# Convolution, attention, convolution and MLP in fp32 on one core: longer loop bodies, later transposes of the maxima, reordered evictions, one residual copy

### Which function is being tuned?

```python
# layer 0: 8 heads of 48, N = 2304 tokens
local = batchnorm(depthwise_conv7x7(x))
qkv = layernorm(x_tokens) @ qkv_w.T + qkv_b
q = q + layernorm(local_tokens)                 # per head
attn = softmax(q @ k.T * 48 ** -0.5)
y = x + (attn @ v) @ proj_w.T + proj_b
# layer 1
z = layernorm(depthwise_conv7x7(y) + dw_b)
z = gelu(z @ w1 + b1)
nx = norm_over_space(z) / (mean_over_channels(norm_over_space(z)) + 1e-6)
out = y + (grn_g * z * nx + grn_b + z) @ w2 + b2
```

### What does the change do?

Conv, norm, qkv and attend get longer bodies or none: convolutions loop over 18 groups instead of 3, attend over ten heads instead of two, qkv, project and norm are written out. In attend the turn of a half of the maxima stands four steps behind its fold instead of one, for PE and for ACT's copy. The first head's 42 units go round three bank pairs, `ps_m` and the two halves of `ps_s`, and its first two scores wait for all 42 reduces. Only the padding rows are cleared, by seven memsets on DVE and four on POOL. In qkv, SP loads the first x chunk and the first half of l before parameters and weights, the weights are split within the first chunk, and ACT's and DVE's evictions are interleaved tile by tile with the normalisation; PE's channel transposes of x move ahead of the tokens of l. `y_conv` is gone: c1 reads `y` itself, per image, in pieces of 288 bytes.

```diff
@@ conv_stage
-    LAST = PG // 3 - 1
+    TURN = 18
+    FULL_TURNS = (PG - 3) // TURN
+    REST = 3 + FULL_TURNS * TURN
...
+        src_v = (src.rearrange("(g c) s b n -> g (c s) b n", c=PC) if len(src.shape) == 4 else
+                 src.rearrange("b (g c) (s n) -> g (c s) b n", c=PC, s=PS))
...
-            with eng.Fori(1, LAST) as i:
-                for k in range(3):
-                    body(i * 3 + k, k)
-            for k in range(3):
-                body(LAST * 3 + k, k)
+            with eng.Fori(0, FULL_TURNS) as i:
+                for k in range(TURN):
+                    body(i * TURN + 3 + k, k % 3)
+            for g in range(REST, PG):
+                body(g, g % 3)
@@ qkv_stage
-            if nb > 1:
-                with eng.Fori(1, nb) as i:
-                    for j in range(NCH):
-                        body(i * NCH + j, j)
+            for it in range(NCH, S):
+                body(it, it % NCH)
...
+            sp.dma_start(xc[:, 0], cols(xs, 0)).then_inc(x_in, 16)
             local_half(0)
+            sp.dma_start(gam[:], ...)
...
@@ qkv_stage, vector
+                if begins:
+                    statistics(it * 2)
+                if ends:
+                    v_low(s, j, 0)
+                if begins:
+                    inverse(it * 2)
+                    normal(0, j, 0)
+                if ends:
+                    v_low(s, j, 1)
...
+                if it == 0:
+                    for n, (hi_w, lo_w, raw) in enumerate(((wv_hi, wv_lo, wv_raw), (wqk_hi, wqk_lo, wqk_raw))):
+                        dve.wait_ge(w_split, n + 1)
...
+                if ends:
+                    k_low(s, j, 0)
+                if begins:
+                    inverse(it * 2 + 1)
+                    normal(1, j, 0)
...
@@ attend_stage
-            if NHEAD > 2:
-                with eng.Fori(0, (NHEAD - 2) // 2) as i:
-                    body(i * 2 + 1, 1, main=True, prev=True, nxt=True)
-                    body(i * 2 + 2, 0, main=True, prev=True, nxt=True)
+            with eng.Fori(0, (NHEAD - 2) // TURN) as i:
+                for j in range(1, TURN + 1):
+                    body(i * TURN + j, j % 2, main=True, prev=True, nxt=True)
...
+        def max_bank(h, u):
+
+            if isinstance(h, int) and h == 0 and u < AHEAD and u % 3:
+                return ps_s[:, u % 3 - 1, :, 0:CHUNK]
+            return ps_m[:, :, 0:CHUNK]
...
+            for g in range(2):
+                pool.memset(f32(k_lo[32:64, g]), 0.0).then_inc(made_k_lo, 1)
+                pool.memset(f32(k_lo[96:128, g]), 0.0).then_inc(made_k_lo, 1)
...
-                    if nxt and n == FOLD_0_AT + 1:
+                    if nxt and n == FOLD_0_AT + TURN_LAG:
                         turn(h + 1, 1 - par, 0)
-                    if main and n == FOLD_1_AT + 1:
+                    if main and n == FOLD_1_AT + TURN_LAG:
                         turn(h, par, 1)
...
+                held = u - 3 if isinstance(h, int) and h == 0 and u < AHEAD else u - 1
+                at_least(pe, mx_red[held % 2], h * HALF + held // 2 + 1)
...
+                if isinstance(h, int) and h == 0 and n < 2:
+                    for odd in range(2):
+                        pe.wait_ge(mx_red[odd], AHEAD // 2)
@@ project_stage
-                    if s % 3 == 2:
-                        at_least(sp, conv_stored, n * CT * 16)
-                        for t in range(CT):
-                            sp.dma_start(y_conv[t * P:(t + 1) * P, n % 2 * HALF_S:(n % 2 + 1) * HALF_S, n // 2],
-                                         yt[:, n % 2, t].rearrange("p (s n) -> p s n", n=RUN)).then_inc(conv_stored, 16)
...
-        conv_stage(nc, "c1", cmask, y_conv, a["taps1"], a["affine1"], local1)
+        conv_stage(nc, "c1", cmask, y, a["taps1"], a["affine1"], local1)
```

More of the change, by code:

```diff
@@ L74, in half_pieces @@
     return ((HALF_S, PS, WB),) if n % 2 else ((0, EARLY_S, 0), (EARLY_S, HALF_S, WB))
-def segments(total, edges):
-    cuts = sorted({0, total, *[e for e in edges if 0 < e < total]})
-    return list(zip(cuts[:-1], cuts[1:]))
 def at_least(eng, sem, count):
@@ L470, in body @@
                 k, m = j % 2, (j + 1) % 2
[L471 removed]
+                begins, turns, ends = now(it), earlier(it, 1), earlier(it, 2)
+                if ends:
+                    v_high(s, j, 0)
+                if begins:
                     deviation(it * 2)
[L473 to L481 removed]
+                if ends:
+                    v_high(s, j, 1)
+                    v_high(s, j, 2)
+                if turns:
                     at_least(act, lo_made, (n - 1) * CT)
@@ L745, in attend_stage @@
     FOLD_1_AT = MAX_FROM + 1
+    TURN_LAG = 4
+    MADE = 7
+    TURN = 10
+    AHEAD = STEPS - MAX_FROM
+    assert (NHEAD - 2) % TURN == 0 and TURN % 2 == 0
     HALF = STEPS // 2
@@ L841, in load @@
                 b, h = g // HEADS, g % HEADS
-                if not first:
+                if first:
+                    sp.wait_ge(made_dve, MADE)
+                else:
                     sp.wait_ge(q_k_hi_in, g * 64)
@@ L847, in load @@
                     sp.dma_start(f32(q[first_row:first_row + HD, g % 2]), src[b, h]).then_inc(q_k_hi_in, 16)
-                if not first:
+                if first:
+                    sp.wait_ge(made_k_lo, 4)
+                else:
                     sp.wait_ge(k_lo_in, g * 32)
@@ L944, in _ @@
             dve.memset(f32(v[:, :, :, ROW:ROW + 1]), 1.0).then_inc(made_dve, 1)
-            dve.memset(f32(q[:]), 0.0).then_inc(made_dve, 1)
-            dve.memset(f32(k_hi[:]), 1.0).then_inc(made_dve, 1)
-            dve.memset(f32(k_lo[:]), 0.0).then_inc(made_dve, 1)
+            for g in range(2):
+                dve.memset(f32(q[32:64, g]), 0.0).then_inc(made_dve, 1)
+                dve.memset(f32(k_hi[32:64, g]), 1.0).then_inc(made_dve, 1)
+                dve.memset(f32(k_hi[96:128, g]), 1.0).then_inc(made_dve, 1)
             def lo_of(h, par, n):
@@ L1003, in _ @@
             pe.wait_ge(made_pool, 3)
[L1004 removed]
+            pe.wait_ge(made_dve, MADE)
+            pe.wait_ge(made_k_lo, 4)
             free = [None]
@@ L1088, in _, with project_stage @@
             bodies(body, pe)
-def project_stage(nc, ident, o, w_in, v_bias, p_bias, x, y, y_conv, nb=B):
+def project_stage(nc, ident, o, w_in, v_bias, p_bias, x, y, nb=B):
     S = nb * NCH
@@ L1191, in image @@
-            def image(i, first=False):
-                for j in range(NCH):
-                    lows(i * NCH + j, j)
-                    if j > 0:
-                        sums(i, j - 1)
-                    elif not first:
-                        sums(i - 1, NCH - 1)
-            image(0, first=True)
-            image(1)
-            with dve.Fori(2, nb) as i:
-                image(i)
-            sums(nb - 1, NCH - 1)
+            for it in range(S + 1):
+                if it < S:
+                    for t in range(CT):
+                        dve.wait_ge(hi_made, it * CT + t + 1)
+                        dve.scalar_tensor_tensor(out=o_lo[:, it % 2, t], in0=ps_t[:, t, 0:CHUNK], scalar=vb[:, t:t + 1],
+                                                 in1=f32(o_hi[:, it % 2, t]), op0=ALU.add,
+                                                 op1=ALU.subtract).then_inc(lo_made, 1)
+                if it >= 1:
+                    s = it - 1
+                    at_least(dve, stored, (s - 1) * 16)
+                    dve.wait_ge(res_in, (s + 1) * 16)
+                    for t in range(CT):
+                        dve.wait_ge(y_done, s * CT + t + 1)
+                        dve.scalar_tensor_tensor(out=yt[:, s % 2, t], in0=ps_y[:, t, 0:CHUNK], scalar=pb[:, t:t + 1],
+                                                 in1=res[:, s % 3, t], op0=ALU.add, op1=ALU.add).then_inc(y_made, 1)
@@ L1227, in _ @@
             turn(0, 0)
-            turn(1, 1)
-            mul(0, 0)
-            with pe.Fori(1, S // 2) as i:
-                turn(i * 2, 0)
-                mul(i * 2 - 1, 1)
-                turn(i * 2 + 1, 1)
-                mul(i * 2, 0)
-            mul(S - 1, 1)
+            for it in range(1, S):
+                turn(it, it % 2)
+                mul(it - 1, (it - 1) % 2)
+            mul(S - 1, (S - 1) % 2)
 def mlp_stage(nc, ident, ones, n1, w1_src, w2_src, b1, grn_g, grn_b, b2, y, out, nb=B):
```

205 lines of the change are left out of this document (101 added, 104 removed).

### What did one profiled run look like?

One profiled execution on the slowest core, in us unless ns is written; L12 is line 12 of the kernel. 1 busy time (PEld: TensorE's weight loads), 2 busy tenths in 40 slices (PEclk: granted clock), 3 DMA queues, 4 the chain that ended last, 5 costly groups with the idle time before them and its releaser, 6 DMA issues. The chain is left out here.

```text
span 6358.9 us, 101253 instructions
## 1 busy us (share of the span) xinstructions
PE 5634.9 (89%) x31248; PEld 5316.8 (84%) x31248; DVE 4063.4 (64%) x6118; ACT 3689.2 (58%) x5612; POOL 2452.6 (39%) x1215
## 2 busy tenths in 40 slices
PE   8868885999999999999999999999867876999999
PEld 7867873998889898989898998889867866898888
DVE  7755554777767676776677777777436765545445
ACT  3334441787778777877787887778712334343333
POOL 5522220555555555555555555555403530000000
PEclk9989996999999999999999999999989998999999
DMA  3356554112121212121211212121194355111111
GB/s 105 109 141 198 186 182 104 27 28 50 28 50 28 50 28 50 28 44 34 43 35 27 50 28 50 28 50 28 45 258 135 110 132 162 42 38 53 34 46 45
DMA packets 533855, 462.26 MB, mean 73 GB/s; under 512 B 326432, under 2 KB 514528, under 8 KB 524000
## 3 DMA queue, kind: packets, MB, share of 16 engines
q1 hardware_dynamic: 455392, 441.55, 27.3%
q10 hardware_dynamic: 77952, 14.47, 1.3%
HBM read 266.88 MB, written 188.74 MB: 72 GB/s over the span
## 5 line engine op out<-in xcount | busy, mean ns | idle before, releaser
L879 POOL TENSOR_TENSOR a_e_lo<-a_e_full,a_e_hi 128x768 fp32r<-128x768 f32 x864 | 1910.3, 2211 | 1661.4 <-ACT a_e_hi L889 1596.5
L960 DVE TENSOR_REDUCE a_mx_part<-a_ps_m 128x2 f32<-128x768 f32 x1728 | 1655.0, 958 | 1006.0 <-PE a_ps_m L1019 915.8
L924 ACT ACTIVATE a_e_full<-a_ps_s 128x768 f32<-128x768 f32 x1728 | 1406.1, 814 | 661.2 <-PE a_ps_s L1034 588.1
L889 ACT ACTIVATE a_e_hi<-a_e_full 128x768 fp32r<-128x768 f32 x1728 | 1448.8, 839 | 0.0
L1034 PE MATMUL a_ps_s<-a_q,a_k_hi 113*128 113x384 f32 x3456 | 1187.6, 344 | 45.9 <-issue 44.8
L1034 PE MATMUL a_ps_s<-a_q,a_k_lo 113*128 113x384 f32 x3456 | 1182.8, 342 | 0.0
L1019 PE MATMUL a_ps_m<-a_k_hi,a_q 112*128 112x384 f32 x3456 | 926.1, 350 | 113.8 <-DVE a_mx_part L960 77.5
L1048 PE MATMUL a_ps_o<-a_e_hi,a_v 128*97 128x384 f32 x3456 | 924.9, 349 | 8.8 <-ACT a_o_t L895 7.3
L1048 PE MATMUL a_ps_o<-a_e_lo,a_v 128*97 128x384 f32 x3456 | 895.6, 341 | 0.0
L953 DVE TENSOR_TENSOR a_e_lo<-a_e_full,a_e_hi 128x768 fp32r<-128x768 f32 x864 | 860.7, 996 | 39.6 <-ACT a_e_hi L889 39.6
L1019 PEld LDWEIGHTS a_ps_m<-a_k_hi,a_q 112*128 112x128 f32 x3456 | 648.8, 195 | 151.7 <-DVE a_mx_part L960 115.3
(11 more groups left out here) (148 smaller groups left out, 7687.6 us busy)
## 6 DMA issues: line engine op xcount, KB each, us to landing
local<-c_res SPq DMA_DIRECT2D x192, 168.0 KB, 2.1
v<-n_v SPq DMA_DIRECT2D x24, 1152.0 KB, 4.4
a_k_hi<-k_hi SPq DMA_DIRECT2D x64, 432.0 KB, 9.7
a_k_lo<-k_lo SPq DMA_DIRECT2D x64, 432.0 KB, 15.4
a_v<-v SPq DMA_DIRECT2D x32, 864.0 KB, 14.1
c_tap_raw<-in_taps SPq DMA_DIRECT2D x192, 96.0 KB, 2.1
c_x_raw<-in_x_conv SPq DMA_DIRECT2D x96, 144.0 KB, 2.2
n_xc<-in_x SPq DMA_DIRECT2D x24, 576.0 KB, 5.9
```

What stands on the lines that cost most here:

```text
L879: pool.tensor_tensor(e_lo[:, e], e_full[:, e], f32(e_hi[:, e]), ALU.subtract).then_inc(lo_pool, 1)
L889: act.activation(e_hi[:, slot(par, n)], e_full[:, slot(par, n)], ACT.Copy).then_inc(e_hi_made, 1)
L924: act.activation(e_full[:, slot(par, n)], ps_s[:, n % 2, :, 0:CHUNK], ACT.Exp, scale=float(HD) ** -0.5).then_inc(e_made, 1)
L960: dve.tensor_reduce(mx_part[:, par, t, 2 * pair:2 * pair + 2], ps_m[:, :, 0:CHUNK], AX.X, ALU.max).then_inc(mx_red[u % 2], 1)
```

### How fast was the old version?

| | us |
|---|---|
| three runs | 6360.7, 6369.9, 6371.7 |
| median | 6369.9 |
| the profiled execution's own time | 6360.7 |
| its span | 6358.9 |
| conv c0 | 400 |
| qkv | 600 |
| start of attend and the first head's maxima | 116 |
| attend | 3461 |
| project | 231 |
| conv c1 | 390 |
| norm | 142 |
| MLP | 1019 |

### Faster or slower?

The edit saved 8.1% of the run time.

The changed kernel takes 5854.1 us (median of three runs, 5848.6 to 5861.6) against 6369.9: a ratio of 0.9195 (95% interval 0.9174 to 0.9216), 516 us less. 5885 was forecast, with a range of 5820 to 5970. A stage is taken here from its first DMA issue, matmul or scores to those of the next, as the timelines show them.

What follows compares the result with a forecast made beforehand. In attention TensorE's gaps and the slow clock after them were taken as the bound. Terms 237 + 44 − 3 + 130 + 65 + 10 + 2 = 485 us off 6360.7 gave 5876, raised 9 to the median: 5885 us, range 5820 to 5970.

Steps and rivals of the forecast that it cites:

- Attention loop: Attention: later turns end the waits on ps_x, ten-head bodies leave 2 of 14 back edges; 237 us less.
- First maxima: First head's 42 units before any scores: with three bank pairs VectorE alone is the bound; 44 us less.
- Start of attention: Clears before attention: six half-size ones on VectorE replace three, with the same gap; 3 us more.
- Qkv: Qkv stage: both eviction waits vanish, chunks fall from 24.0 to 18.5 us, start gains 4; 130 us less.
- the two places "without slack": Qkv's new order: tokens of l after the third normalised tile, third K output after first k_lo; next to no slack.
- Rival A: Qkv isn't freed: bursty transfers and tight order give 21.3 us a chunk, half the gain lost, 5950; chance 0.13.
- Project: Project stage: without y_conv stores chunks fall from 8.95 to 6.4 us, and the end gains 6; 65 us less.
- Convolutions: c0 and c1: waits belong to the groups, 25 of 30 back edges of each go; 10 us less.
- Rival B: Convolutions: longer bodies make back edges dear, 8.8 us each, 70 in all, and the 10 gained go; 5965; chance 0.10.
- Norm: Norm stage, unrolled: 2 us less, an estimate.
- Rival C: Attention: the row of maxima comes late for its scores, 1.85 us at each of 62 turns, 115; 6000; chance 0.05.
- Rival D: Straight code: instruction fetches stall TensorE, making it slower than before; 200 stalls would give 6585; chance 0.03.

Runs made afterwards that it cites:

- lag4_only: Kernel before with only the turns of the maxima, and ScalarE's copies of them, three steps later; loop of two heads kept: 6258 us, ratio 0.9799.
- lag4_lo_on_pool: Kernel before with the turns of the maxima three steps later and all low parts of the exponentials on GpSimd, none on VectorE: 6301 us.

### Why was the prediction right, point by point?

**Attention loop**: right in sum (237 forecast, 241.1) and in both terms. An edge was put at 8.8 us, 12 of them at 105 us; the run with the longer bodies alone gave 110.1. The later turn was put at 132 and gave 131 on top of these bodies. That the two terms simply add up, which the sum took for granted, is borne out by the medians (113 and 120 us alone) within their intervals; in the profiled execution the later turn alone gave only 94.6. In its trace three heads stay in a slow order of VectorE and GpSimd behind an edge, up to steps 30 and 44. In the trace of before four heads behind an edge (112.8 to 115.9 us) start in the same order, and in all four VectorE's last long low part (over 1.1 us) stands at step 14, where TensorE pauses 1.8 to 2.7 us at the turn. So that pause may have ended it; but one head of `lag4_only` left the order at step 14 without a turn there, so it isn't shown. The two edges left were put at 18 us and gave 26.2 when they went: the heads around each edge were 9 us longer in the changed kernel, which is the forecast, and most other heads became some 0.3 us shorter each, for which I have no cause.

**First maxima**: 44 forecast, 47.5. The bound was VectorE, as said, at 0.87 us a unit by the starts of two of its reduces, below the 0.96 us of a single one that the term used; successive reduces overlap by some 0.09 us. TensorE, at a granted clock of 0.50 there, is busy all through that stretch as well, but its weight loads wait for these reduces: 9.5 us in 26 waits (last row) and 4.5 us in 13 more into `ps_m`.

```profile
898.86 0.95 DVE L1023 TENSOR_REDUCE a_mx_part<-a_ps_m 128x2 f32<-128x768 f32 x1
899.73 1.81 DVE L1023 TENSOR_REDUCE a_mx_part<-a_ps_s 128x2 f32<-128x768 f32 x2
...
PEld a_ps_s L1085 <- DVE a_mx_part L1023: 9.5, 26, 0.5
```

**Start of attention**: −3 forecast, −0.3. The gap between clears that I carried over as 0.91 us is 0.43 to 0.54 after clears of half the size. From start to start it is 4.81 us for 4608 columns and 2.40 to 2.52 for 2304: duration and gap together go with the columns, so six take what three took. GpSimd's four clears, without a row before, take 2.0 us each and are done first.

```profile
862.26 2.01 POOL L924 MEMSET a_k_lo<- 32x2304 f32 x1
...
869.15 1.98 DVE L1010 MEMSET a_k_hi<- 32x2304 f32 x1 [0.54 <-issue]
```

**Qkv**: 130 forecast, 139.5. Chunks of 18.24 us against 18.5: the two places "without slack" cost nothing. The rest, 7 us, is the start, forecast at 4: the first V output stands 37.2 us behind the stage's first DMA issue instead of 44.6. Rival A is out (no wait for a DMA at a share of 0.76). The reason given, the order, holds, as the runs with the old order (132 us back) and with the old loop (nothing back) show.

**Project**: 65 forecast, 73.0. Chunks take (4297.5 − 4155.2) / 23 = 6.19 us, where the middle of the bounds, 6.4, was taken: the three transfers run at 278 GB/s. The end gave 9.5 and not 6.

```profile
L1256 PE MATMUL p_ps_t<-ident,p_o_tok x216: 270/273/476, 4155.2 to 4297.5; 128*128 128x128 f32 x108
```

**Convolutions**: 10 forecast, 11.6, but that was luck, as the working was wrong. The edges were held to be worth 13 us at most, since the waits belong to the groups. They do, but an edge costs more than these waits show: fewer edges give 19 us (10.1 + 9.2), and a loss of 8 that the working doesn't have takes the difference back. Rival B had the right direction and a size far too large: an edge of a body of 18 groups costs 1.5 to 1.8 us (6.0 and 7.2 us over four), more than one of a short body (0.56) and far below 8.8. **Norm**: 2 forecast, an estimate without a row; writing it out gave −0.2.

**Rival C** is out by a wide margin: the row takes 2.3 to 6.0 us, and 18.5 were there. **Rival D** is out: straight code is the fastest of all. **The step to the median**: 9 us were added because the profiled run of before lay below its median by so much; in the changed kernel it is 5. The four large terms all came out 3.5 to 9.5 us above their forecasts, so apart from the convolutions the sum, 485 forecast and 512 measured in the profiled executions, owes nothing to errors that cancel.

### What carries over to other kernels?

Price a loop's back edge from its own rows, idle time and slow stretch behind it together, before deciding on its length: here it was 9 us in a loop of two attention heads, nothing that could be measured in one of six chunks, and 0.56 us in one of three convolution groups. When a shared buffer makes an engine wait for its last reader, look for the next place in the program at which the reader has long been done: one step was all but enough, and the row that had three steps less still had three times what it needs. And where evictions alternate between two engines, put them in the order in which TensorE asks for their banks; in qkv that, with one group of transposes moved, brought 132 of 139.5 us. Test two gains that look independent alone and together, and look at how far the runs of each spread before a difference from one profile is called an interaction.

### What did the runs show of the hardware that was not expected?

VectorE and GpSimd exclude each other when both run an operation that reads two operands from SBUF. In `lag4_only`, VectorE's subtraction takes 0.95 us when no operation of GpSimd is under way at its start (772 of 864), at the median 1.26 with less than 0.5 us of one to go, and 2.42 with 1.5 us or more to go: the rest of GpSimd's operation and its own time. In the changed kernel only 21 of 864 are longer than 1.1 us, in the kernel before 50, in `lag4_only` 85. The maxima, whose operand is in PSUM, take 0.96 us with GpSimd under way or not. The Trainium skill, "SBUF — State Buffer", section "SBUF: two separate sides", says just this: the two engines share a port pair that is locked by whoever starts first, for the whole instruction, and VectorE needs it with two SBUF inputs against a GpSimd operation that reads SBUF. The times above agree. What the runs add is that the order of the two can tip over behind a stall and then last for 15 to 22 of the 27 low parts that VectorE has in a head, in heads that are 11 to 18 us longer than the 105.0 of the others.

A back edge stops more than TensorE, and each engine goes on in its own time. At the edge of the earlier trace rows, where TensorE goes on after 3.50 us, VectorE waits 7.41 us for nothing that the profile shows:

```profile
1440.22 0.96 DVE L960 TENSOR_REDUCE a_mx_part<-a_ps_m 128x2 f32<-128x768 f32 x1 [7.41 <-issue]
```

Where GpSimd had work for every step, products waited up to 8.2 us for it behind an edge (`lag4_lo_on_pool`).
